# Cross attention of a perceiver layer: prologue and attention in one program, the maximum a whole pair ahead, 64-row matmuls in pairs

## The chip, the cores and the metric

The kernel runs on one core of a Trainium2 chip. The metric is the device time of one execution in microseconds (us). The engines meant below are TensorE (PE; its weight loads are PEld), VectorE (DVE), ScalarE (ACT), GpSimd (POOL) and SyncE (SP), which issues most transfers.

## The reference

One layer of three blocks, each added to the 512 x 512 state `x` after a layer norm: cross attention to a context of 8192 keys, causal self attention, and a mixture of 8 experts. The change touches the first block only:

```python
x = x + _L0_xattn_ref(_layernorm(x, axis=-1), ctx_768, Wq, Wk, Wv, Wo, bo)
...
q = x @ Wq          # 512 queries, 512 -> 16 heads of 64
k = context @ Wk    # 8192 keys,   384 -> 16 heads of 64
v = context @ Wv
sim = jnp.einsum('bhid,bhjd->bhij', q, k) * SCALE
attn = jax.nn.softmax(sim, axis=-1)
out = jnp.einsum('bhij,bhjd->bhid', attn, v)
return out @ Wo + bo
```

Products are made of fp16 halves: a value is a high half and the rest as a low half, and high x high, high x low and low x high are summed in PSUM.

## The kernel before

Four programs follow each other with a barrier between: `prologue`, `cross_attention`, `self_attention`, `experts`.

`prologue` normalises `x`, projects the queries of all 16 heads in fp32 (L254) and stores them to DRAM by pairs of heads (L214); meanwhile ACT (L218) and DVE (L234) split the context, in 16 pieces of 512 keys, into halves that stay in SBUF.

`cross_attention` goes through 8 pairs of heads, each in 4 chunks of 2048 keys (an "item"), each in 16 steps; a step is 256 keys of one head. In a step PE makes two banks of scores (L542: high halves of the keys stacked on low ones, 128 rows, against the query's high half twice; L544: 65 rows, the key's high half against the query's low half, the 65th row subtracts the maximum). ACT takes the exponential of each bank (L662, 512 columns) and makes its high half in fp16 (L684, 1024 columns); the low half is a subtraction, the first 512 columns on DVE (L769), the others on POOL (L435). PE then weighs the values (L564, L566). Between them stand the jobs of the next chunk: key projections (L502; evacuated by ACT L642 and DVE L741, one instruction per head, and POOL L457 copies the high half to a second tile), value projections (L510; ACT L647, DVE L748) and maxima (L518, then DVE L755 over 512 columns). The maximum is that of a chunk, so at the end of each chunk DVE rescales what is summed so far (L785, L792). When a pair begins, and one chunk later, ACT copies the next queries into the stacked tile (L630) and DVE makes their low half (L710). L524 transposes the maxima to a row.

Each engine's program is written out in order; `PLAN` says which jobs stand in which step, and semaphores hold an engine until its data is there. PSUM: three banks of scores, three of jobs (`work`), two of sums (`pv`). SP loads weights and queries per pair, stores the pair's result to DRAM, and at the end loads all of it back for `self_attention`, which begins with its transposes (L963).

Of the kernel before, what the change touches and what calls it, by code (L numbers as in the profile page):

```python
# [21 lines left out]
P = 128  # L22
# [13 lines left out]
CHUNK = 2048  # L36
NCHUNK = NKEY // CHUNK
KB = CHUNK // P
DUOS = KB // 2
STEPS = 2 * DUOS  # L40
KT = CHUNK // 512
# [9 lines left out]
EXP_SCALE = 1.0 / (Q_SCALE * KV_SCALE * math.sqrt(DH))  # L51

# [11 lines left out]
RING = 4  # L64
HEAD = 4

PSTEPS = NCHUNK * STEPS
KV_KEYS = 256
KV_JOBS = CHUNK // KV_KEYS
LAG = 2  # L70


def job_plan():

    steps = [[] for _ in range(STEPS)]
    k_at = [3 * (n // 2) + n % 2 for n in range(KV_JOBS)]  # L80
    v_at = [s for s in range(STEPS) if s not in k_at]
    for n in range(KV_JOBS):
        steps[k_at[n]].append((("K", n), False))
        steps[v_at[n]].append((("V", n), False))
    free = [s for s in range(2, STEPS + 2) for _ in range(2)]
    for h in range(2):
        for t in range(KT):
            for q in range(QT):
                s = next(s for s in free if s > k_at[2 * t + 1])
                free.remove(s)  # L90
                steps[s % STEPS].append((("M", h, q, t), s >= STEPS))
    steps[STEPS - 2].append((("R", 0), False))
    steps[4].append((("R", 1), True))
    for s in steps:
        s.sort(key=lambda j: j[0][0] not in "KV")
    return steps


PLAN = job_plan()
BANKS = 3  # L100
JOBS = sum(map(len, PLAN)) + 1
EARLY = [job for step in PLAN for job, late in step if not late]
LATE = sum(late for step in PLAN for _, late in step)

NUMBER = {job: n for n, (job, late) in enumerate(j for step in PLAN for j in step)}
FIRST_NUMBER = {job: LATE + n for n, job in enumerate(EARLY)}
LAST_NUMBER = {job: n for n, job in enumerate(j for step in PLAN for j, late in step if late)}
KV_ORDER = {job: n for n, job in enumerate(j for j in EARLY if j[0] in "KV")}
LAST_MAX = [("M", h, QT - 1, KT - 1) for h in range(2)]
WK_STEP = STEPS - 4  # L110
assert JOBS % BANKS == 0 and max(NUMBER, key=NUMBER.get) == EARLY[-1]
RING_S = 3
FIRST_BANKS = BANKS + RING_S
POOL_COLS = 512
# [40 lines left out]
def prologue(nc, a, dram, keep):  # L155

    with ExitStack() as ctx:
        sb = lambda name, shape, dt=F32: ctx.enter_context(nc.sbuf_tensor(name, shape, dt))
        sem = lambda name: ctx.enter_context(nc.semaphore(name))
        PIECE = 512  # L160
        NPIECE = NKEY // PIECE
        RAWS = 4
        raw = sb("ctx_raw", [P, RAWS, CT, PIECE])
        x = sb("x_in", [P, QT, D])
        xn = sb("xn", [P, QT, D])
        xnT = sb("xnT", [P, DT, T])
        wq = sb("wq", [P, DT, HX * DH])
        qout = sb("qout", [P, 2, T])
        stats = sb("stats", [P, QT, 6])
        mv = sb("mv", [P, QT, 2])  # L170
        rs = sb("rs", [P, 7, QT])
        ps = [ctx.enter_context(nc.psum_tensor(f"pp{i}", [P, 512], F32)) for i in range(4)]
        x_loaded, wq_loaded = sem("x_loaded"), sem("wq_loaded")
        q_stored = [sem("q_stored0"), sem("q_stored1")]
        raw_loaded = [sem(f"raw_loaded{i}") for i in range(RAWS)]
        ctx_hi, ctx_lo = sem("ctx_hi"), sem("ctx_lo")
        ln_step, root = sem("ln_step"), sem("root")
        turned, turned_out = sem("turned"), sem("turned_out")
        q_ready, q_out = sem("q_ready"), sem("q_out")
        ident_set = sem("ident_set")  # L180
        with nc.Block() as block:

            @block.sync
            def _(sp):
                sp.dma_start(x[:], a["x"][0].rearrange("(t p) d -> p t d", p=P)).then_inc(x_loaded, 16)
                sp.dma_start(wq[:], a["L0_xattn_Wq"].rearrange("(k p) n -> p k n", p=P)).then_inc(wq_loaded, 16)
                for n in range(NPIECE):
                    if n >= RAWS:
                        sp.wait_ge(ctx_lo, n - RAWS + 1)
                    sp.dma_start(raw[:, n % RAWS], a["ctxT"].rearrange("(k p) n -> p k n", p=P)[  # L190
                        :, :, n * PIECE:(n + 1) * PIECE]).then_inc(raw_loaded[n % RAWS], 16)

            @block.gpsimd
            def _(pool):
                nc.gpsimd.memset(keep.ident[:], 0.0).then_inc(ident_set, 1)
                nc.gpsimd.memset(keep.ident16[:], 0.0).then_inc(ident_set, 1)
                pool.wait_ge(ident_set, 2)
                for m in (keep.ident, keep.ident16):
                    nc.gpsimd.affine_select(out=m[:], in_=m[:], compare_op=ALU.not_equal, fill=1.0, base=0,
                                            pattern=[[-1, P]], channel_multiplier=1).then_inc(ident_set, 1)  # L200

            @block.scalar
            def _(act):
                act.wait_ge(ln_step, LN_VAR)
                nc.scalar.activation(rs[:, 1, :], rs[:, 0, :], ACT.Sqrt).then_inc(root, 1)

                def q_leaves(n):

                    act.wait_ge(q_ready, n + 1)
                    if n >= 2:  # L210
                        act.wait_ge(q_stored[n % 2], 16 * (n // 2))
                    nc.scalar.activation(qout[:, n % 2, :], ps[n % 4][:], ACT.Copy).then_inc(q_out, 1)
                    act.wait_ge(q_out, n + 1)
                    act.dma_start(dram.q[n], qout[:, n % 2, :]).then_inc(q_stored[n % 2], 16)  # L214

                for n in range(NPIECE):
                    act.wait_ge(raw_loaded[n % RAWS], 16 * (n // RAWS + 1))
                    nc.scalar.activation(keep.ctx[:, 0, :, n * PIECE:(n + 1) * PIECE], raw[:, n % RAWS], ACT.Copy,  # L218
                                         scale=CTX_SCALE).then_inc(ctx_hi, 1)
                    if n >= NPIECE - PAIRS:  # L220
                        q_leaves(n - NPIECE + PAIRS)
                for s in q_stored:
                    act.wait_ge(s, 16 * PAIRS // 2)

            @block.vector
            def _(dve):
                dve.wait_ge(x_loaded, 16)
                layer_norm_rows(nc, dve, x, xn, stats, mv, rs, ln_step, root)
                for t in range(DT):
                    dve.wait_ge(turned, t + 1)  # L230
                    nc.vector.tensor_copy(xnT[:, t, :], ps[t][:]).then_inc(turned_out, 1)
# [1337 lines left out]
```

## Time and profile before

| what | value |
| --- | --- |
| median of 3 runs | 2238.4 us (2238.0 to 2242.64) |
| the profiled execution's own time | 2240.55 us |
| its span | 2238.8 us |
| PE busy, share of the span | 2004.3 us, 90% |
| DVE | 1819.9 us, 81% |
| ACT | 1711.2 us, 76% |
| POOL | 1071.4 us, 48% |
| mean granted clock of PE | 0.958 |

Busy time is the sum of an engine's instructions; overlapping matmuls count once. The granted clock is 1 at 2.4 GHz and 0.5 at 1.2 GHz. The profiled execution's time is 1.75 us above its span, and 0.1% above the median of the runs. Two executions of this kernel differ by up to 0.2%.

### The profile page before, as it was taken

How to read it: one execution, taken by the hardware profiler on the slowest of the kernel's cores; microseconds unless marked ns; L12 is line 12 of the kernel's file. 1: busy time of each engine (PE TensorE's matmuls, PEld its weight loads, DVE VectorE, ACT ScalarE, POOL GpSimd, SP SyncE). 2: the span in 40 equal slices, each digit the busy share in tenths (PEclk: the TensorE clock that was granted, in tenths of full speed). 3: DMA queues.
4: the chain of work that ended last, by engine and by line, in shares of the span. 5: the costliest groups of instructions: out<-in, count | busy, mean ns of one | idle time of the engine just before them, and what ended most of it. 6: DMA issues, size and time to landing. Idle time of an engine off the chain costs nothing. (4 is left out here: it accounts for less than half of the span.)

```text
span 2238.8 us, 51744 instructions
## 1 busy us (share of the span) xinstructions
PE 2004.3 (90%) x20412; PEld 1354.0 (60%) x20412; DVE 1819.9 (81%) x3366; ACT 1711.2 (76%) x2690; POOL 1071.4 (48%) x1071
## 2 busy tenths in 40 slices
PE   6599889988998899889988998899889978777999
PEld 2366666666666676667666666667667644354444
DVE  6699889988998899889988998899889943575543
ACT  5388888888988888889888888888888871583442
POOL 0356556655665566556655665565555660020000
PEclk9899999999999999999999999999999999897999
DMA  8000000000000000000000000000000050003320
GB/s 314 25 6 2 2 2 18 2 1 10 10 2 1 18 2 2 1 18 1 2 1 18 2 2 2 18 2 2 2 6 2 2 191 3 17 2 105 112 84 19
DMA packets 30349, 57.70 MB, mean 26 GB/s; under 512 B 2968, under 2 KB 6168, under 8 KB 30112
## 3 DMA queue, kind: packets, MB, share of 16 engines
q1 hardware_dynamic: 28960, 52.35, 6.7%
q8 instruction: 160, 2.62, 0.5%
q10 hardware_dynamic: 1152, 2.10, 0.2%
q14 instruction: 77, 0.63, 0.1%
HBM read 48.15 MB, written 5.24 MB: 24 GB/s over the span
## 5 line engine op out<-in xcount | busy, mean ns | idle before, releaser
L435 POOL TENSOR_TENSOR pl<-p,ph 128x512 f16<-128x512 f32 x512 | 687.2, 1342 | 581.0 <-ACT ph L684 567.6
L662 ACT ACTIVATE p<-scores,ln_p 128x512 f32<-128x512 f32 x1024 | 694.4, 680 | 43.5 <-PE scores L544 28.9
L755 DVE TENSOR_REDUCE cmx<-work 128x1 f32<-128x512 f32 x1011 | 653.7, 682 | 7.9
L684 ACT ACTIVATE ph<-p 128x1024 f16<-128x1024 f32 x512 | 540.9, 1056 | 41.9 <-ACT p L662 0.7
L564 PE MATMUL pv<-vt,ph 128*128 128x129 f16 x4096 | 499.1, 222 | 6.0 <-POOL pl L435 2.8
L769 DVE TENSOR_TENSOR pl<-p,ph 128x512 f16<-128x512 f32 x512 | 442.9, 865 | 40.7 <-ACT ph L684 24.4
L566 PE MATMUL pv<-vt,pl 128*128 128x65 f16 x4096 | 471.1, 194 | 0.0
L566 PEld LDWEIGHTS pv<-vt,pl 128*128 128x128 f16 x4096 | 371.4, 98 | 119.6 <-issue 6.3
L564 PEld LDWEIGHTS pv<-vt,ph 128*128 128x128 f16 x4096 | 382.6, 98 | 81.2 <-DVE acc L792 9.8
L457 POOL TENSOR_TENSOR sb<-sa,ones 64x256 f16<-64x256 f16 x512 | 339.2, 662 | 134.4 <-issue 38.5
L542 PE MATMUL scores<-qa,sa 128*128 128x512 f16 x1024 | 393.6, 384 | 3.7 <-ACT p L662 2.0
L518 PE MATMUL work<-sa,qa 128*128 128x512 f16 x1011 | 390.3, 387 | 6.3 <-DVE mb L710 3.0
L544 PE MATMUL scores<-mb,sb 65*128 65x512 f16 x1024 | 394.8, 385 | 0.0
L502 PE MATMUL work<-store,w_hl 128*128 128x256 f16 x2268 | 304.3, 282 | 82.1 <-DVE sa L741 71.3
L502 PEld LDWEIGHTS work<-store,w_hl 128*128 128x128 f16 x2268 | 222.5, 100 | 183.4 <-DVE sa L741 84.8
L510 PEld LDWEIGHTS work<-w_hl,store 128*128 128x128 f16 x4536 | 271.1, 98 | 87.1 <-DVE sa L741 27.8
L510 PE MATMUL work<-w_hl,store 128*128 128x128 f16 x4536 | 296.5, 220 | 14.4 <-DVE sa L741 11.5
L741 DVE SCALAR_TENSOR_TENSOR sa<-work,sa 64x256 f16<-64x256 f32 x504 | 212.6, 422 | 51.0 <-ACT sa L642 36.9
L642 ACT ACTIVATE sa<-work 64x256 f16<-64x256 f32 x504 | 188.7, 374 | 80.5 <-PE work L502 63.2
L647 ACT ACTIVATE vt<-work 128x256 f16<-128x256 f32 x252 | 97.5, 387 | 72.6 <-PE work L510 72.3
L518 PEld LDWEIGHTS work<-sa,qa 128*128 128x128 f16 x1011 | 100.5, 99 | 73.5 <-DVE cmx L755 6.9
L542 PEld LDWEIGHTS scores<-qa,sa 128*128 128x128 f16 x1024 | 100.5, 98 | 20.9 <-ACT p L662 6.7
(189 smaller groups left out, 1689.5 us busy)
## 6 DMA issues: line engine op xcount, KB each, us to landing
ctx_raw<-in_ctxT SPq DMA_DIRECT2D x16, 768.0 KB, 7.1
store<-in_L_ffn_w_in SPq DMA_DIRECT2D x8, 1024.0 KB, 7.3
store<-in_L_ffn_w_out SPq DMA_DIRECT2D x8, 1024.0 KB, 5.5
wq<-in_L_xattn_Wq SPq DMA_DIRECT2D x1, 2048.0 KB, 10.5
q_by_pair<-qout ACTq DMA_DIRECT2D x8, 256.0 KB, 4.1
q_raw<-q_by_pair SPq DMA_DIRECT2D x8, 256.0 KB, 3.5
o_by_pair<-out SPq DMA_DIRECT2D x8, 256.0 KB, 2.0
store<-in_L_xattn_Wo SPq DMA_DIRECT2D x1, 2048.0 KB, 8.6
```

What stands on the lines that cost most here:

```text
L435: nc.gpsimd.tensor_tensor(pl[:, d % RING, cols], p32[:, d % 2, cols], ph[:, d % RING, cols], ALU.subtract).then_inc(pl_pool, 1)
L502: i = nc.tensor.matmul(W[:, 0:KV_KEYS], w_hl[:, 0, w, k, :], C[:, x, k, keys], start=(k == 0 and (w, x) == (0, 0)), stop=(k == CT - 1 and ...
L510: i = nc.tensor.matmul(W[:, b * P:(b + 1) * P], C[:, x, k, k0:k0 + P], w_hl[:, 1, w, k, :], start=(k == 0 and (x, w) == (0, 0)), stop=(k = ...
L518: i = nc.tensor.matmul(W[:], QA[:, par, h, q * P:(q + 1) * P], SA[:, par, h, kt * 512:(kt + 1) * 512], start=True, stop=True)
L542: nc.tensor.matmul(bank[:], SA[:, par, h, kb * P:(kb + 1) * P], QA[:, par, h, :], start=True, stop=False)
L544: i = nc.tensor.matmul(bank[:], SB[0:DH + 1, par, h, kb * P:(kb + 1) * P], MB[0:DH + 1, par, h, :], start=False, stop=True)
L564: nc.tensor.matmul(O[:, q // 2, o:o + VW], ph[:, at, cols], VT[:, par, kb, h, :], start=(kb == 0 and q % 2 == 0), stop=False, skip_group_c ...
L566: i = nc.tensor.matmul(O[:, q // 2, o:o + DH + 1], pl[:, at, cols], VT[:, par, kb, h, 0:DH + 1], start=False, stop=(kb == KB - 1), skip_gr ...
L662: nc.scalar.activation(p32[:, d % 2, b * T:(b + 1) * T], bank[:], ACT.Exp, bias=ln_p[:], scale=EXP_SCALE).then_inc(exp_done, 1)
L684: nc.scalar.activation(ph[:, d % RING, :], p32[:, d % 2, :], ACT.Copy).then_inc(ph_ready, 1)
L755: nc.vector.tensor_reduce(cmx[:, h, q, kt:kt + 1], W[:], X_AXIS, ALU.max).then_inc(job_free, count_of(job))
L769: nc.vector.tensor_tensor(pl[:, d % RING, cols], p32[:, d % 2, cols], ph[:, d % RING, cols], ALU.subtract).then_inc(pl_ready, 1)
```

## The change

`prologue` and `cross_attention` become one program that works in cycles. A cycle is a block of 256 keys for both heads of a pair; there are 8 x 32 = 256 of them, and 38 early cycles ahead of them that only project keys and take maxima.

- Key projections run 38 blocks ahead of the scores, maxima 35, value projections one. So the maximum over all 8192 keys of a pair is known before its first score: nothing is rescaled, and the sums of a pair stay in PSUM over all of its keys.
- Keys lie in a ring of 40 blocks with the two heads on rows 0 to 63 and 64 to 127 (`KH` high, `KL` low). Scores and maxima are matmuls of 64 rows, written in twos, one for each head, into two banks. A score is four such twos: high x high, low x high, high x low, and a constant row that subtracts the maximum. Before it was two matmuls of 128 and 65 rows for a head.
- Each ACT exponential, DVE maximum and low half now covers both heads: 1024 columns. All low halves are on POOL. Key evacuation is one instruction of 128 rows for each of ACT and DVE; the copy on POOL is gone. Both halves of the values are made by DVE.
- Weighing the values takes three matmuls of 65, 64 and 65 columns in place of two of 129 and 65.
- PSUM: three slots of two banks whose roles rotate from cycle to cycle, and two banks of sums.
- The queries are projected in 8 of the early cycles and kept in SBUF, both halves; each pair's result takes their place there. The stores to DRAM and the loads back are gone. The context's low half is made by POOL (L290 of the changed kernel) from a copy that ACT scales in place.
- The loads for `self_attention` are issued during the last pair, as the context's space comes free.

```diff
-CHUNK = 2048
...
+BLOCK = 256
...
+K_AHEAD = 38
+M_AHEAD = 35
+K_RING = 40
+V_RING = 4
+S_SLOTS = 3
+P32_RING = 3
+P_RING = 4
...
+        Q_AFTER = {1: 0, 3: 1, 6: 2, 9: 3, 12: 4, 15: 5, 18: 6, 21: 7}
+        def role(i, c):
+            return slot[(i - c) % S_SLOTS]
...
+                def scores(c, n, W):
...
+                    for h, rows in halves():
+                        nc.tensor.matmul(W[:, h, :], KH[rows, cols], Q[rows, p, 0, :], start=True, stop=False)
+                    for h, rows in halves():
+                        nc.tensor.matmul(W[:, h, :], KL[rows, cols], Q[rows, p, 0, :], start=False, stop=False)
+                    for h, rows in halves():
+                        nc.tensor.matmul(W[:, h, :], KH[rows, cols], Q[rows, p, 1, :], start=False, stop=False)
+                    for h, rows in halves():
+                        i = nc.tensor.matmul(W[:, h, :], ONE[rows, :], MR[rows, p % 2, :], start=False, stop=True)
...
+                def cycle(c):
...
+                        scores(c, 0, role(0, c))
...
+                        scores(c, 1, role(1, c))
+                    if has_m(c):
+                        pe.wait_ge(k_lo, min(c + K_AHEAD, BLOCKS))
+                        pe.wait_ge(v_done, c + 1)
+                        maxima(2 * (c + M_AHEAD), role(2, c))
+                        pe.wait_ge(exp_done, 2 * c + 1)
+                        maxima(2 * (c + M_AHEAD) + 1, role(0, c))
+                    if c >= 2:
+                        weigh(2 * c - 3)
+                    if j != 1 and 1 <= c <= BLOCKS:
+                        weigh(2 * c - 2)
...
+                    if has_k(c) or has_v(c):
+                        pe.wait_ge(exp_done, 2 * c + 2)
+                    if has_k(c):
+                        project_keys(c + K_AHEAD, role(1, c)[:, 0])
+                    if has_v(c):
+                        project_values(c + 1, role(1, c)[:, 1])
...
+                for k in range(2 * BLOCKS):
+                    pool.wait_ge(ph_ready, k + 1)
+                    nc.gpsimd.tensor_tensor(PL[:, k % P_RING], p32[:, k % P32_RING], ph[:, k % P_RING],
+                                            ALU.subtract).then_inc(pl_ready, 1)
...
+                def cycle(c):
+                    exp(2 * c, role(0, c))
+                    exp(2 * c + 1, role(1, c))
+                    probabilities_high(2 * c)
+                    if has_k(c):
+                        keys_high(c + K_AHEAD, role(1, c)[:, 0])
+                    probabilities_high(2 * c + 1)
+                    weights_high(c)
```

PE's order where the change matters most, in the middle of the program. Before, scores, one job and the weighing of a step follow each other (`work` is the bank of a job, `pv` the sums):

```order
L564 MATMUL pv<-vt,ph 128x129
L566 MATMUL pv<-vt,pl 128x65
L524 MATMUL work<-ident,m 1x128 x4
L542 MATMUL scores<-qa,sa 128x512
L544 MATMUL scores<-mb,sb 128x512
L510 MATMUL work<-w_hl,store 128x128 x18
L542 MATMUL scores<-qa,sa 128x512
L544 MATMUL scores<-mb,sb 128x512
L518 MATMUL work<-sa,qa 128x512
L564 MATMUL pv<-vt,ph 128x129
L566 MATMUL pv<-vt,pl 128x65
```

Now a cycle's two slots of scores and two of maxima stand together, ten twos of 64-row matmuls in a row (`store` is the context, `queries_then_o` the queries, slots are numbered):

```order
L314 MATMUL slot1<-store,w_hl 128x256 x9
L326 MATMUL slot1<-w_hl,store 128x128 x18
L347 MATMUL slot2<-queries_then_o,k_high 128x512 x2
L349 MATMUL slot2<-queries_then_o,k_low 128x512 x2
L351 MATMUL slot2<-queries_then_o,k_high 128x512 x2
L353 MATMUL slot2<-max_rows,unit_rows 128x512 x2
L347 MATMUL slot0<-queries_then_o,k_high 128x512 x2
L349 MATMUL slot0<-queries_then_o,k_low 128x512 x2
L351 MATMUL slot0<-queries_then_o,k_high 128x512 x2
L353 MATMUL slot0<-max_rows,unit_rows 128x512 x2
L337 MATMUL slot1<-k_high,queries_then_o 128x512 x2
L337 MATMUL slot2<-k_high,queries_then_o 128x512 x2
```

Behind them come 48 matmuls of the weighing, and the next projections. The scores of 256 keys of two heads were 8 matmuls of 512 columns and are 16; the maxima were 4 and are 4.

DVE's order in the middle of the program, before (L755 takes a maximum over 512 columns, L769 is a low half, L741 and L748 are evacuations):

```order
L755 TENSOR_REDUCE cmx<-work 128x1 x2
L769 TENSOR_TENSOR pl<-p,ph 128x512
L748 SCALAR_TENSOR_TENSOR vt<-work,vt 128x4x64
L755 TENSOR_REDUCE cmx<-work 128x1 x2
L762 TENSOR_SCALAR mb<-work 1x512
L769 TENSOR_TENSOR pl<-p,ph 128x512
```

and now, one cycle and the next one's first row (`k_low` is the low half of the keys, L600 the maximum over 512 columns of each of two heads):

```order
L591 TENSOR_SCALAR vt<-slot 128x4x64
L593 SCALAR_TENSOR_TENSOR vt<-slot,vt 128x4x64
L600 TENSOR_REDUCE cmx<-slot 128x2 x2
L573 SCALAR_TENSOR_TENSOR k_low<-slot,k_high 128x256
L591 TENSOR_SCALAR vt<-slot 128x4x64
```

The low halves of the probabilities left DVE; its instructions read PSUM alone or PSUM and one tile.

## Rows read from the trace of the kernel before

**Rows 1.** Scores to last weighing: length, PE, PEld, DVE, ACT, POOL busy, clock, DMA

```profile
103.60:1835.00 1731.40, 1601.30 (x18184) 1139.84 (x18184) 1544.22 (x2888) 1499.16 (x2402) 1024.65 (x1022) 0.97 0.03 11
```

**Rows 2.** The same columns for one pair of heads in the middle

```profile
984.00:1202.00 218.00, 202.35 (x2304) 144.74 (x2304) 197.02 (x369) 188.68 (x305) 129.02 (x130) 0.98 0.02 6
```

**Rows 3.** Waits, 200 to 1700 us: who for whom, total, times, longest

```profile
PEld work L502 <- DVE sa L741: 78.2, 28, 5.4
...
DVE mb L710 <- ACT qa L630: 55.3, 14, 4.0
```

**Rows 4.** Timeline of PE, two stretches of a step: start, duration, instruction

```profile
1002.78 1.17 PE L510 MATMUL work<-w_hl,store 128*128 128x128 f16 x18
1003.79 0.38 PE L542 MATMUL scores<-qa,sa 128*128 128x512 f16 x1
1004.01 0.38 PE L544 MATMUL scores<-mb,sb 65*128 65x512 f16 x1
...
1004.50 0.19 PE L566 MATMUL pv<-vt,pl 128*128 128x65 f16 x1
1004.53 0.22 PE L564 MATMUL pv<-vt,ph 128*128 128x129 f16 x1
...
1005.79 1.15 PE L502 MATMUL work<-store,w_hl 128*128 128x256 f16 x9
1006.77 0.38 PE L542 MATMUL scores<-qa,sa 128*128 128x512 f16 x1
```

**Rows 5.** Timeline of PE around a matmul with one column of weights

```profile
1791.04 0.19 PE L566 MATMUL pv<-vt,pl 128*128 128x65 f16 x1
1791.16 0.38 PE L524 MATMUL work<-ident,m 128*1 128x128 f16 x4
1791.48 0.39 PE L542 MATMUL scores<-qa,sa 128*128 128x512 f16 x1
```

**Rows 6.** Groups of instructions: busy us, mean ns of one, idle before

```profile
L662 ACT ACTIVATE p<-scores,ln_p 128x512 f32<-128x512 f32 x1024 | 694.4, 680 | 43.5 <-PE scores L544 28.9 <-POOL pl L435 6.8
L435 POOL TENSOR_TENSOR pl<-p,ph 128x512 f16<-128x512 f32 x512 | 687.2, 1342 | 581.0 <-ACT ph L684 567.6 <-POOL sb L457 12.5
L755 DVE TENSOR_REDUCE cmx<-work 128x1 f32<-128x512 f32 x1011 | 653.7, 682 | 7.9
L684 ACT ACTIVATE ph<-p 128x1024 f16<-128x1024 f32 x512 | 540.9, 1056 | 41.9 <-ACT p L662 0.7 <-PE pv L566 0.7
...
L748 DVE SCALAR_TENSOR_TENSOR vt<-work,vt 128x256 f16<-128x256 f32 x252 | 104.6, 415 | 5.4 <-ACT vt L647 5.3
...
L542 PEld LDWEIGHTS scores<-qa,sa 128*128 128x128 f16 x1024 | 100.5, 98 | 20.9 <-ACT p L662 6.7 <-DVE vt L748 2.2 <-issue 0.3
...
L647 ACT ACTIVATE vt<-work 128x256 f16<-128x256 f32 x252 | 97.5, 387 | 72.6 <-PE work L510 72.3
...
L254 PE MATMUL pp<-xnT,wq 128*128 128x512 f32 x64 | 30.1, 632 | 2.5 <-ACT qout L212 1.6 <-DVE xnT L231 0.9
...
L218 ACT ACTIVATE store<-ctx_raw 128x1536 f16<-128x1536 f32 x16 | 23.7, 1483 | 15.0 <-DMA ctx_raw<-in_ctxT 12.5 <-ACT qout L212 2.4
...
L1198 DVE TENSOR_REDUCE mx<-bank 128x1 f32<-128x256 f32 x16 | 6.6, 415 | 0.0
```

**Rows 7.** Single lines of POOL: duration ns min/median/max, first and last start

```profile
L435 POOL TENSOR_TENSOR pl<-p,ph x512: 1152/1158/1677, 110.5 to 1832.7; 128x512 f16<-128x512 f32 x171
...
L477 POOL TENSOR_TENSOR out<-acc,rec x16: 612/612/613, 337.1 to 1837.6; 128x256 f32<-128x256 f32 x16
```

**Rows 8.** Timeline of the prologue: the layer norm's last step

```profile
10.73 1.92 DVE L146 TENSOR_SCALAR xn<-x_in,mv,rs 128x512 f32<-128x512 f32 x4
```

**Rows 9.** Single lines: scores, last weighing and self attention's first transposes, as in rows 7

```profile
L542 PE MATMUL scores<-qa,sa x1024: 376/379/635, 103.6 to 1828.6; 128*128 128x512 f16 x171
...
L566 PE MATMUL pv<-vt,pl x4096: 190/193/263, 118.4 to 1835.0; 128*128 128x65 f16 x196
...
L963 PE MATMUL bank<-ident,store x32: 272/320/445, 1841.0 to 1846.1; 128*128 128x128 f32 x32
```

More of the change, by code:

```diff
@@ L62 @@
 H_SCALE = 16.0
[L64 to L114, printed above, removed]
 def one_of(n):
@@ L173, in prologue @@
[L173 to L180, printed above, removed]
+        C, Q, o_all = keep.ctx, keep.q, keep.o_all
@@ new lines, in cross_attention @@
+        cm = sb("cm", [P, 2 * QT])
+        m16 = sb("m16", [P, 2 * QT], F16)
+        rec = sb("rec", [P, 2, QT])
+        stats, mv, rs = sb("stats", [P, QT, 6]), sb("mv", [P, QT, 2]), sb("rs", [P, 7, QT])
+        slot = [ctx.enter_context(nc.psum_tensor(f"slot{i}", [P, 2, 512], F32)) for i in range(S_SLOTS)]
+        O = ctx.enter_context(nc.psum_tensor("pv", [P, 2, 512], F32))
+        O_view = O[:, :, 0:QT * (DH + 1)].rearrange("p h (q n) -> p h q n", n=DH + 1)
+        x = p32[:, 0:2].rearrange("p a (b n) -> p (a b) n", n=D)
@@ new lines, in has_v, with has_m, has_s, has_r @@
+        def has_v(c):
+            return 0 <= c + 1 < BLOCKS
+        def has_m(c):
+            return 0 <= c + M_AHEAD < BLOCKS
+        def has_s(c):
+            return 0 <= c < BLOCKS
+        def has_r(c):
+            return c % NBLOCK == NBLOCK - 2 and 0 <= c + 2 < BLOCKS
+        def has_o(c):
+            return c % NBLOCK == 1 and c > NBLOCK
+        def k_cols(g, width=BLOCK):
+            at = g % K_RING * BLOCK
+            return slice(at, at + width)
+        def early_bank(g, queries):
+            return (g + sum(k < g for k in Q_AFTER) + queries) % 2
@@ L181, in prologue, with halves @@
+        def halves():
+            return [(h, slice(h * DH, (h + 1) * DH)) for h in range(2)]
         with nc.Block() as block:
@@ new lines, in _, with free @@
+                load_w(1, 0)
+                for b in range(3, NBLOCK):
+                    if b >= LOADS:
+                        sp.wait_ge(ctx_hi, b - LOADS + 1)
+                    load_ctx(b)
+                for p in range(1, PAIRS):
+                    for n in range(2):
+                        sp.wait_ge(w_split[n], p)
+                        load_w(n, p)
+                k, into = keep, keep.loaded
+                def free(floats):
+                    sp.wait_ge(v_filled, BLOCKS - NBLOCK + -(-floats // (CT * BLOCK)))
@@ L200, in _ @@
                                             pattern=[[-1, P]], channel_multiplier=1).then_inc(ident_set, 1)
+                nc.gpsimd.memset(ONE[:], 0.0).then_inc(consts_set, 1)
+                nc.gpsimd.memset(MR[:], 0.0).then_inc(consts_set, 1)
+                nc.gpsimd.memset(VT[:, :, :, DH:DH + 1], KV_SCALE).then_inc(consts_set, 1)
+                pool.wait_ge(consts_set, 3)
+                for _, rows in halves():
+                    nc.gpsimd.memset(ONE[rows.start:rows.start + 1], M_UNIT).then_inc(consts_set, 1)
@@ L698, in _ @@
+                for c in range(FIRST, 0):
+                    early_cycle(c)
+                for c in range(0, BLOCKS):
+                    cycle(c)
             @block.vector
@@ L843, in rope_constants @@
+                w_low(0, 0)
+                dve.wait_ge(x_loaded, 16)
+                layer_norm_rows(nc, dve, x, x, stats, mv, rs, ln_step, root)
+                for c in range(FIRST, 0):
+                    early_cycle(c)
+                for c in range(0, LAST + 1):
+                    cycle(c)
 def rope_constants():
```

930 lines of the change are left out of this document (355 added, 575 removed).

## The prediction

> **What bounds the kernel now.** The busy times by stretch come first, because the change touches one stretch. From the first score at 103.6 us to the last weighing at 1835.0 us [rows 9] it holds 1731.4 us of the span of 2238.8 [rows 1], 77%. Ahead of it lie the prologue and the first chunk's jobs; from self attention's first transposes at 1841.0 us [rows 9] to the end are 397.8 us that the change leaves as they are.
>
> Seven equal stretches of 218.4 us (218 or 219 us each, one shown) are the pairs of heads. In one PE is busy 202.35 us (93%), DVE 197.0 (90%), ACT 188.7 (87%), POOL 129.0 (59%) [rows 2]. A pair has 32 times 256 keys, so 256 keys of both heads cost 218.4 / 32 = 6.83 us. That is the number to beat: call it the cycle. No engine is alone in front; a gain on one only helps if PE, DVE and ACT all fall below it.
>
> The waits add the other thing to see: PE stands behind DVE's key evacuation for 78.2 us in 28 waits, and DVE behind ACT's query copies for 55.3 us in 14 (two a pair, 4 us each) [rows 3]. Copying queries in the middle of the pipeline empties it. The change has no such copies after its early cycles.
>
> **PE's part of the new cycle.** Since matmuls overlap, I count from start to start, not by duration. One of 512 columns takes 0.22 us (1003.79 to 1004.01), 2.4 GHz over 512 columns, so 0.216; 65 columns take 0.03, 129 take 0.06; nine of the key projection 0.98 (1005.79 to 1006.77), eighteen of the value projection 1.01 [rows 4]. Weight loads are hidden throughout, even behind 65 columns.
> - Scores: 16 matmuls of 512 columns in 8 twos. Nothing in the trace shows two matmuls on different halves of the rows, so their price is bounded from both sides: a two costs one matmul (0.216) or two (0.43). I take 0.216: rows 0 to 63 and 64 to 127 share neither weights nor bank. 8 x 0.216 = 1.73.
> - Maxima: 2 twos, 0.43.
> - Weighing: 48 matmuls of 64 or 65 columns at 0.03, 1.44. (Before, 16 times 0.09, the same.)
> - Projections: 0.98 + 1.01 = 1.99, as before.
>
> Sum 5.59 us. If twos are concurrent PE has less to do than now; the old count is 8 + 4 matmuls of 512 columns (2.59), 1.44 and 1.99: 6.02.
>
> Two additions. First, the shape of the array changes twice a cycle, from full to half rows and back. The nearest rows are those of the maximum's transposes, with one column of weights: the gap ahead is 0.12 where 0.03 is usual, and four matmuls of 128 columns take 0.32 where eighteen take 1.01, that is 0.22 for four [rows 5, 4]. So both changes together cost 0.19. Bounds: nothing, and twice the tail of a matmul (0.38 - 0.22 = 0.16), 0.32. I take the row. The Trainium skill (TensorEngine Tiling (Array Packing), "Key Properties") says that a change of tiling mode drains TensorE; read as a full tail at each change it gives 0.32, 0.13 more a cycle, some 29 us more over 221 cycles. The trace's 0.19 is nearer to half of that.
>
> Second, the second slot of maxima goes into the bank pair of the first scores and waits for their exponential. ACT costs 680 ns for 512 columns, and 512 more columns add (1483 - 1056) = 427 ns [rows 6]: 1.11 us for 1024, at most 2 x 0.68 = 1.36. From the first score: stream 0.86, tail 0.16, exponential 1.11, handover about 0.05 = 2.18; PE is there at 1.73 + 0.22 = 1.95. It waits 0.23 (0 to 0.5). **The cycle is 5.59 + 0.19 + 0.23 = 6.0 us**, if no other engine is slower:
> - ACT: 2 x 1.11 + 2 x 1.056 + 0.39 for the keys = 4.7.
> - DVE: a maximum over 1024 columns is 682 + 2 x (682 - 415) = 1216 ns [rows 6]; two, and three evacuations at 0.415, are 3.7. It loses the low halves, the rescaling and all row copies.
> - POOL: 256 columns 612 ns, 512 columns 1158 (median) [rows 7], so 1024 cost 1158 + 1092 = 2250 ns; two are 4.5. At the mean of 1342 [rows 6], which I read as collisions with DVE's low halves that now go, 5.4. Either hides behind 6.0, barely the second.
>
> Walking the waits of one cycle from its first score: exponentials end at 2.2 and 3.3, high halves at 4.4 and (behind the key evacuation at 5.2 to 5.6) 6.7; POOL's low halves end at 6.7 and 9.0; PE needs the first at 9.5, in the next cycle. DVE's evacuation of the values ends 0.9 into the next cycle, the maxima at 3.3 and 4.5 of their own, ahead of the scores at 6.0. Each is covered by at least 0.5 us; ACT and POOL run one cycle behind PE and the rings of 3 and 4 allow it. Queries, rows and weights per pair lie in this slack.
>
> **The ends.** In the last 35 cycles there are no maxima, and hardly any keys: PE 1.73 + 1.44 + 1.01 + 0.19 = 4.4, ACT 4.3, POOL 4.5. I take 4.6 (5.4 with POOL's mean).
>
> The early part is what the change adds. DVE limits it: two maxima and an evacuation, 2.85 us in each of 35 cycles, 100 us; PE needs 1.4, ACT and POOL about 2 for context and keys. The first comes at about 25 us: the layer norm ends at 12.7 [rows 8] and now queues behind a weight half and two context blocks (+2), then transposes (4), the first queries and two keys (6). Queries cost PE 30.1 / 8 = 3.8 us each [rows 6], more than a cycle's slack, so each of the other seven adds about 2 us: 14. Scores start at 25 + 100 + 14, about 140 us (130 to 155), where before they start at 103.6 [rows 9].
>
> At the end 6 us for the last low half and weighing, 2 for the barrier; before the way from the last weighing to the transposes took 6.0 with the store and load of the result. Loads for self attention are issued some 30 cycles ahead and hide.
>
> **The sum.** 140 + 221 x 6.0 (1326) + 35 x 4.6 (161) + 8 + 397.8 = 2033, with the 1.75 us around the span 2035, against the profiled 2240.55; the median is 0.1% lower. So 206 us or 9% faster: 221 cycles gain 0.83 each (183), the last 35 gain 2.2 each (78), the start loses 36, and the rest is the ends and rounding.
>
> **Rivals.**
> - *Twos run one behind the other* (slower). The change doesn't do what it says: 10 twos at +0.216 are 2.16 a cycle; PE's wait for the exponential vanishes: 5.59 + 2.16 + 0.19 = 7.94, late cycles 6.1. 140 + 1755 + 213 + 8 + 398 + 2 = 2516. For it: no row shows concurrency, and 65 rows cost as much as 128 [rows 4]. It decides from a cycle of 6.93 us, so from 0.09 us lost for each two: less than half of the full loss.
> - *Weight loads come out in the open.* A load takes 98 ns [rows 6] and is hidden while the array is used whole. If with half rows it must wait until the matmul on its rows is over, each two costs 0.31, the cycle 6.98, late ones 5.2: 140 + 1543 + 182 + 408 = 2273, slower by 1.4%. The Trainium skill (TensorE: Matmul & The Clock Gate, "The mechanism") says that loads overlap running matmuls only when the row group differs; in a chain of twos the next load goes to rows still in use. The hidden loads of [rows 4] speak against so strict a reading, as those rows are in use too.
> - *POOL becomes the bound.* At its slowest, 1677 ns for 512 columns [rows 7], a cycle is 6.7 and late ones as long: 140 + 1481 + 235 + 410 = 2266. Its collisions should go with L769.
> - *The clock halves.* Granted clock is 0.97 over the stretch [rows 1] and falls where PE idles; with 0.4 us idle in 6 it should stay. If half rows or 65 columns brought it to 1.2 GHz, the cycle would be above 11 us and the time above 3200.
>
> **Chances.** Concurrent as worked out 0.74; one behind the other 0.12; loads in the open 0.06; POOL 0.04; clock 0.02; another wait 0.02. The first case alone spans 1930 (no switch cost, no wait, start at 130) to 2165 (switch 0.32, wait 0.5, cycle 6.4, start 150, late cycles 5.4). The range reaches on to about break-even, 1945 to 2250. Differences under 0.2% can't be told from none. Faster 0.80, same 0.01, slower 0.19.
>
> **What will show it.** In PE's timeline the two matmuls of a two start within some 10 ns of each other and the next two 0.22 later (right), or each starts 0.22 behind the last (wrong). A pair takes 192 us, not 218. POOL's 1024 columns take 2.25 us, ACT's exponential 1.11, DVE's maximum 1.22. The first score starts near 140 us, DVE busy before it. The waits list PE behind the exponential, 0.2 us a cycle. I am wrong by tens of us if the early part is not DVE's, or PE's clock is low there; by hundreds only if the twos don't overlap.

## The result, and the profile after

| | before | after |
| --- | --- | --- |
| median | 2239.02 us (2238.0 to 2242.64, 4 runs) | 2083.68 us (2083.09 to 2086.07, 4 runs) |
| ratio | 1 | 0.9306, 95% interval 0.9289 to 0.9322 |
| span | 2238.8 us | 2084.3 us |
| mean granted clock | 0.958 | 0.973 |

The change makes the kernel 155 us or 6.9% faster. The forecast was 2035 us: the sign is right, the forecast is 49 us too low, and the measured time is inside its range of 1945 to 2250 us, which reached on to no gain at all. Of the 206 us forecast, three quarters came.

The busy times of the whole execution, from the page of the changed kernel:

```profile
PE 1938.7 (93%) x26364; PEld 1291.2 (62%) x26364; DVE 1202.6 (58%) x1758; ACT 1312.4 (63%) x1603; POOL 1172.1 (56%) x576
```

DVE fell from 81% to 58% and ACT from 76% to 63%: PE now stands alone in front. The windows show it by stage (columns as in [rows 1]): the early cycles, 194 us in the middle of the scores, and their last 195 us, from 1524 us on without maxima.

```profile
25.00:145.00 120.00, 92.83 (x551) 48.68 (x549) 99.59 (x120) 63.30 (x103) 46.19 (x28) 0.97 0.24 72
...
900.00:1094.00 194.00, 187.95 (x2955) 133.33 (x2951) 119.95 (x164) 131.42 (x157) 131.80 (x62) 0.99 0.02 4
...
1485.00:1680.00 195.00, 193.50 (x3518) 138.34 (x3512) 57.18 (x108) 162.20 (x172) 175.86 (x84) 1.00 0.14 45
```

The middle one answers to [rows 2], and is not full: 6 of 194 us have PE idle. Now one cycle in PE's timeline (start, duration, instruction), which answers to [rows 4]:

```profile
1002.60 0.39 PE L347 MATMUL slot<-queries_then_o,k_high 64*128 64x512 f16 x2
1002.82 0.38 PE L349 MATMUL slot<-queries_then_o,k_low 64*128 64x512 f16 x2
...
1004.12 0.38 PE L353 MATMUL slot<-max_rows,unit_rows 64*128 64x512 f16 x2
1004.33 0.81 PE L337 MATMUL slot<-k_high,queries_then_o 64*128 64x512 f16 x4
1005.08 0.20 PE L377 MATMUL pv<-vt,ph 128*128 128x65 f16 x1
...
1006.56 1.14 PE L314 MATMUL slot<-store,w_hl 128*128 128x256 f16 x9
...
1008.64 0.39 PE L347 MATMUL slot<-queries_then_o,k_high 64*128 64x512 f16 x2
```

Two matmuls ("x2", 0.39 us together) start as one and the next two follow 0.22 us later: the halves of the array work at once. From 1002.60 to 1008.64 the cycle is 6.04 us: scores 1.73; two slots of maxima and the gap behind them 0.75; weighing 1.48; projections 0.98 and 1.10.

The groups (as in [rows 6]: busy us, mean ns of one, idle before) give the size of each 1024-column instruction:

```profile
L294 POOL TENSOR_TENSOR pl<-p,ph 128x1024 f16<-128x1024 f32 x512 | 1089.2, 2131 | 476.1 <-ACT ph L534 476.1
L600 DVE TENSOR_REDUCE cmx<-slot 128x2 f32<-128x1024 f32 x512 | 603.7, 1221 | 251.9 <-PE slot L337 251.9
L534 ACT ACTIVATE ph<-p 128x1024 f16<-128x1024 f32 x512 | 535.5, 1054 | 0.0
L527 ACT ACTIVATE p<-slot 128x1024 f32<-128x1024 f32 x512 | 496.4, 1021 | 167.3 <-PE slot L353 167.3
```

Forecast were 2250, 1216, 1056 and 1110 ns. So where are the missing 49 us? The waits (total us, times, longest) point to it:

```profile
PEld slot L337 <- ACT p L527: 111.0, 208, 0.5
...
PEld slot L337 <- DVE k_low L573: 37.5, 13, 2.9
...
DVE w_hl L559 <- ACT w_hl L482: 35.2, 14, 4.0
```

The first is the foreseen one, of half a us a cycle as the records count it; on PE's starts it is the 0.21 by which a cycle exceeds its work. The two below are new: 13 times each in the cycles, of 2.9 and 2.4 us (the 14th of the last row, with its 4.0, stands at the start of the program). Measured from score to score, most cycles are 6.04 us, but 13 of them are 8.4 or 9.8 to 10.0, 43 us more in all, at the 14th and the 22nd cycle of a pair. All engines in one of them (223 us):

```profile
222.01 1.05 ACT L534 ACTIVATE ph<-p 128x1024 f16<-128x1024 f32 x1
...
222.96 0.51 ACT L482 ACTIVATE w_hl<-w_raw 128x384 f16<-128x384 f32 x1
...
223.14 2.13 POOL L294 TENSOR_TENSOR pl<-p,ph 128x1024 f16<-128x1024 f32 x1 [0.38 <-ACT ph L534]
...
223.50 2.17 DVE L559 SCALAR_TENSOR_TENSOR w_hl<-w_raw,w_hl 128x384 f16<-128x384 f32 x1 [2.40 <-ACT w_hl L482]
...
225.60 0.41 DVE L573 SCALAR_TENSOR_TENSOR k_low<-slot,k_high 128x256 f16<-128x256 f32 x1
225.93 0.41 DVE L591 TENSOR_SCALAR vt<-slot 128x256 f16<-128x256 f32 x1
226.38 0.42 DVE L593 SCALAR_TENSOR_TENSOR vt<-slot,vt 128x256 f16<-128x256 f32 x1
...
226.95 0.61 PE L337 MATMUL slot<-k_high,queries_then_o 64*128 64x512 f16 x4 [2.42 <-DVE vt L593]
```

Twice a pair the weights of a later pair are split: ACT makes the high half as the last job of its cycle, behind both high halves of the probabilities; DVE makes the low half as the last of its own. But ACT's cycle ends much later than DVE's. DVE stands 2.40 us at L559, then L559 itself takes 2.17 us; only then come the evacuations of keys and values, for which PE's next maxima wait.

Why 8.4 us in one such cycle and 9.8 to 10.0 in another? In all of them PE stands 2.4 us; what differs is the clock that it was granted behind it. Two stretches of that kind, in the long cycles at 223 and at 273 us (columns as in [rows 1], the clock is third from the end):

```profile
227.50:231.00 3.50, 3.50 (x77) 3.35 (x75) 2.66 (x3) 0.85 (x2) 1.30 (x1) 1.00 0.03 9
277.40:280.60 3.20, 2.92 (x40) 2.12 (x41) 2.40 (x3) 0.00 (x0) 2.12 (x1) 0.50 0.22 66
```

Five of the 13 cycles kept a clock of 1.00 and took 8.42 us, 2.4 more than the others. In eight it was 0.50 (1.2 GHz) behind the wait, and they took about 1.5 us more still. So of the 43 us, 31 are the wait and 12 the clock that fell after it.

### The profile page after: what moved, and what is told of

Its sections match the earlier page's. It is cut to its first block and busy times, and to the rows that moved or that the text cites. A ratio compares the mean times of both kernels' runs of the same rounds, so it can differ in the third digit from the quotient of the medians.

```text
span 2084.3 us, 59712 instructions
## 1 busy us (share of the span) xinstructions
PE 1938.7 (93%) x26364; PEld 1291.2 (62%) x26364; DVE 1202.6 (58%) x1758; ACT 1312.4 (63%) x1603; POOL 1172.1 (56%) x576
## 5 line engine op out<-in xcount | busy, mean ns | idle before, releaser
L294 POOL TENSOR_TENSOR pl<-p,ph 128x1024 f16<-128x1024 f32 x512 | 1089.2, 2131 | 476.1 <-ACT ph L534 476.1
L600 DVE TENSOR_REDUCE cmx<-slot 128x2 f32<-128x1024 f32 x512 | 603.7, 1221 | 251.9 <-PE slot L337 251.9
L527 ACT ACTIVATE p<-slot 128x1024 f32<-128x1024 f32 x512 | 496.4, 1021 | 167.3 <-PE slot L353 167.3
L377 PEld LDWEIGHTS pv<-vt,ph 128*128 128x128 f16 x4096 | 378.5, 97 | 71.3 <-issue 52.5
L377 PE MATMUL pv<-vt,ph 128*128 128x65 f16 x4096 | 413.6, 195 | 3.0 <-POOL pl L294 3.0
L379 PE MATMUL pv<-vt,ph 128*128 128x64 f16 x4096 | 412.0, 196 | 0.0
L379 PEld LDWEIGHTS pv<-vt,ph 128*128 128x128 f16 x4096 | 382.6, 98 | 0.0
L326 PE MATMUL slot<-w_hl,store 128*128 128x128 f16 x4608 | 299.6, 219 | 0.3 <-ACT p L527 0.3
L326 PEld LDWEIGHTS slot<-w_hl,store 128*128 128x128 f16 x4608 | 276.9, 98 | 5.8 <-ACT p L527 0.5
L314 PE MATMUL slot<-store,w_hl 128*128 128x256 f16 x1962 | 253.1, 275 | 1.0 <-ACT p L527 1.0
L337 PE MATMUL slot<-k_high,queries_then_o 64*128 64x512 f16 x1024 | 194.2, 384 | 57.3 <-DVE vt L593 31.5
L347 PE MATMUL slot<-queries_then_o,k_high 64*128 64x512 f16 x1024 | 196.9, 381 | 0.4 <-DVE max_rows L619 0.4
L353 PE MATMUL slot<-max_rows,unit_rows 64*128 64x512 f16 x1024 | 194.2, 376 | 0.0
L349 PE MATMUL slot<-queries_then_o,k_low 64*128 64x512 f16 x1024 | 194.2, 376 | 0.0
L351 PE MATMUL slot<-queries_then_o,k_high 64*128 64x512 f16 x1024 | 194.2, 376 | 0.0
```

Of the source, the lines that this page charges most:

```text
L294: nc.gpsimd.tensor_tensor(PL[:, k % P_RING], p32[:, k % P32_RING], ph[:, k % P_RING], ALU.subtract).then_inc(pl_ready, 1)
L314: i = nc.tensor.matmul(W[:, 0:BLOCK], w_hl[:, p % 2, 0, w, k, :], C[:, b, z, k, :], start=(k == 0 and (w, z) == (0, 0)), stop=(k == CT - 1 ...
L326: i = nc.tensor.matmul(W[:, n * P:(n + 1) * P], C[:, b, z, k, n * P:(n + 1) * P], w_hl[:, p % 2, 1, w, k, :], start=(k == 0 and (z, w) == ...
L337: i = nc.tensor.matmul(W[:, h, :], Q[rows, p, 0, q * P:(q + 1) * P], KH[rows, k_cols(p * NBLOCK + 2 * g, 2 * BLOCK)], start=True, stop=True)
L347: nc.tensor.matmul(W[:, h, :], KH[rows, cols], Q[rows, p, 0, :], start=True, stop=False)
L349: nc.tensor.matmul(W[:, h, :], KL[rows, cols], Q[rows, p, 0, :], start=False, stop=False)
```

## The experiments

Every ratio below is to the kernel before, run on the same chip. In expectations and results "the changed kernel" is the one above.

### ACT's weight split moved to the start of its cycle

```diff
                 def cycle(c):
+                    weights_high(c)
                     exp(2 * c, role(0, c))
...
                     probabilities_high(2 * c + 1)
-                    weights_high(c)
```

> The changed kernel with ScalarE's two weight splits of a pair (L482) moved from the end of their cycle to its start, ahead of the exponentials, so that VectorE no longer waits for them. Theory: in 13 of the 221 cycles VectorE waits about 2.4 us for this split and its own half then takes about 2 us, so the values of the next block are late and TensorE stands 2.4 or 3.9 us; with the split ready the half ends about 2.4 us earlier and the evacuations stay inside VectorE's slack. Those cycles come down to 6.04 to 7 us, the time to about 2050 us (2040 to 2062). Rival: the collision with GpSimd (about 2 us where the half takes 0.55 alone) is what makes them late, the wait is hidden: no more than 10 us gained, 2074 or above.

Measured: 2042.87 us (2042.59 to 2043.03), ratio 0.9113 (0.9098 to 0.9129), as expected, and 41 us faster than the changed kernel (by the two ratios 43). All 13 long cycles are now 6.04 us, DVE no longer waits at L559, and the granted clock stays at 1.00 there. The same place in this kernel:

```profile
221.04 2.13 POOL L294 TENSOR_TENSOR pl<-p,ph 128x1024 f16<-128x1024 f32 x1 [1.40 <-ACT ph L534]
```

```profile
221.44 2.15 DVE L559 SCALAR_TENSOR_TENSOR w_hl<-w_raw,w_hl 128x384 f16<-128x384 f32 x1
```

L559 still takes 2.15 us beside POOL, but some 2.4 us earlier in its cycle, and it costs nothing. To take out the wait alone is enough; no run took out the slow instruction alone.

### DVE's low half a cycle later

```diff
-                    weights_low(c)
+                    weights_low(c - 1 if c > 0 else c)
```

> The changed kernel with VectorE's half of the weight split one cycle later in its order, ScalarE as it was. Theory (VectorE's wait for ScalarE makes TensorE stand): no wait any more, the same as with ScalarE's half early, 2040 to 2062 us. Rival (the collision with GpSimd): the half still takes about 2 us and the long cycles stay, 2074 or above.

Measured: 2042.91 us (2041.22 to 2044.92), ratio 0.9116 (0.9101 to 0.9131). The remedy from the other side gives the same time, and L559 takes 2.15 us here too, so the 41 us belong to the order of the two engines' lists.

### Scores written head by head

```diff
                     for h, rows in halves():
                         nc.tensor.matmul(W[:, h, :], KH[rows, cols], Q[rows, p, 0, :], start=True, stop=False)
-                    for h, rows in halves():
                         nc.tensor.matmul(W[:, h, :], KL[rows, cols], Q[rows, p, 0, :], start=False, stop=False)
-                    for h, rows in halves():
...
```

> The changed kernel with the eight matmuls of a slot of scores written head by head, four on rows 0 to 63 and then four on rows 64 to 127, in place of in twos; maxima stay in twos. Theory (the two halves of the rows work at once only when neighbours in the order lie on different ones): a slot then takes seven matmuls of 0.216 us in place of four, the cycle grows by 1.1 to 1.3 us and loses the 0.2 us wait for the exponential: 6.9 to 7.15 us, late cycles 5.5; time 2300 to 2350 us, slower than the kernel before. Rival (the engine finds the concurrency itself, or it comes from somewhere else): within 10 us of the changed kernel's 2084.

Measured: 2092.51 us (2089.56 to 2095.18), ratio 0.9331 (0.9315 to 0.9346); a cycle is 6.07 us. My expectation was wrong and its rival right: the time is 9 us from that of the changed kernel. The matmuls are written L347, L348, L349, L350 for one head and then the same for the other. They start like this:

```profile
1010.15 0.40 PE L347 MATMUL slot<-queries_then_o,k_high 64*128 64x512 f16 x2
1010.38 0.39 PE L348 MATMUL slot<-queries_then_o,k_low 64*128 64x512 f16 x2
1010.60 0.39 PE L349 MATMUL slot<-queries_then_o,k_high 64*128 64x512 f16 x2
```

The second head's first matmul starts with the first head's first, ahead of three matmuls written before it. So this run did not price the concurrency; the next two did.

### Scores of both heads on one half of the rows

```diff
                 def scores(c, n, W):
...
-                    for h, rows in halves():
+                    for h, rows in ((0, slice(0, DH)), (1, slice(0, DH))):
```

> Scores and maxima of both heads read rows 0 to 63 of keys, queries and maximum row; everything else, the number, shape and order of the instructions too, is as in the changed kernel. The second head's scores are thus those of the first: that part of the computation is wrong. It prices the concurrency itself. My theory, since the head by head kernel did not serialise: what makes two matmuls one is that they sit on different halves of the rows. Then each of the ten twos of a cycle costs 0.43 us in place of 0.216, the cycle is 5.59 + 2.16 + 0.18 = 7.93 us in place of 6.04, PE's wait for the exponential is gone, late cycles are 6.1 in place of 4.41, and the time is about 2084 + 221 x 1.89 + 35 x 1.7 = 2560 us (2520 to 2600), 14% slower than the kernel before. Rival: the weight loads, hidden so far, come out in the open when each follows a matmul on the same half: each of the 20 loads adds up to 0.1 us, the cycle is near 9.9 and the time near 3000. Second rival: two banks are enough for matmuls of 64 rows to overlap, whatever the rows: the time stays at 2084.

The kernel that ran changed the eight twos of scores, not the two of maxima of which the expectation also speaks. The other three loops of `scores` are changed like the one shown. For eight twos the same working gives 6.04 + 1.73 - 0.21 = 7.56 us a cycle.

Measured: 2447.68 us (2446.6 to 2452.28), ratio 1.0932 (1.0913 to 1.095), slower than the kernel before. The cycle is 7.55 us, cycles without maxima 6.14 in place of 4.41, which is 1.73 more. By these sizes alone the time would be 2084 + 221 x 1.52 + 35 x 1.73 = 2480 us; it is 33 less because the 13 long cycles lose 0.9 us each here (8.42 against 7.55), 11 in all in place of 43. PE's timeline, and the first loads of L349 in that of the weight loads:

```profile
1005.40 0.60 PE L347 MATMUL slot<-queries_then_o,k_high 64*128 64x512 f16 x2
1005.84 0.59 PE L349 MATMUL slot<-queries_then_o,k_low 64*128 64x512 f16 x2
...
1008.00 0.59 PE L351 MATMUL slot<-queries_then_o,k_high 64*128 64x512 f16 x2
1008.22 0.39 PE L337 MATMUL slot<-k_high,queries_then_o 64*128 64x512 f16 x1
1008.43 0.38 PE L353 MATMUL slot<-max_rows,unit_rows 64*128 64x512 f16 x1
```

```profile
1005.62 0.31 PEld L349 LDWEIGHTS slot<-queries_then_o,k_low 64*128 64x128 f16 x2
```

Two things are to be read. A two on one half takes 0.43 to 0.44 us (1005.40 to 1005.84), so it is the different rows that make two matmuls one. And nothing is added for loads: L349's first weights load from 1005.62, while the second L347 streams on the same rows, and the matmuls keep their 0.216. The Trainium skill (TensorE: Matmul & The Clock Gate, "The mechanism") says that a load overlaps a running matmul only when the row group differs; the same section also lets a load go ahead when it goes to the background weight buffer. Read as strictly as the rival read it, the first would have put each load in the open, and the measurement decides against it. The last two rows show again a start out of written order: a maximum (L337) starts ahead of the L353 written before it.

### Maxima on the same half too

The same edit in `maxima`; now all ten twos of a cycle lie on rows 0 to 63.

> The run before this one (one row half) changed the scores alone: its maxima still lay on both halves. Here the maxima of both heads read rows 0 to 63 too, so all ten twos of a cycle are on one half; the second head's maxima and scores are the first's, so that part of the computation is wrong. With the scores alone the cycle measured 7.55 us, 6.04 + 1.73 less the 0.22 of PE's wait for the exponential. Theory (a two costs 0.43 us on one half, and matmuls on different halves may start out of their written order): two more serial twos give 7.55 + 0.43 = 7.98 us, 0.43 more, if the second head's maxima cost nothing there beside the scores, and late cycles stay as they were: 2447.7 + 221 x 0.43 = 2543 us (2530 to 2555). Rival: PE takes matmuls strictly in written order; then the maxima's twos cost 0.216 each there as here, and the same 0.43 us are added, but in the run with the scores alone the trace must show each maximum behind the last score, and a two of maxima starting together.

Measured: 2552.72 us (2547.45 to 2560.16), ratio 1.1409 (1.1381 to 1.1438), a cycle 7.98 us, 0.43 more than in the run above. With all matmuls on one half they start in written order:

```profile
1009.84 0.59 PE L353 MATMUL slot<-max_rows,unit_rows 64*128 64x512 f16 x2
1010.27 0.59 PE L337 MATMUL slot<-k_high,queries_then_o 64*128 64x512 f16 x2
```

This is the rival "twos run one behind the other" of the prediction, made real: it priced the cycle at 7.94 and the late ones at 6.1 us, measured are 7.98 and 6.14.

### The second maxima behind the first weighing

```diff
                         maxima(2 * (c + M_AHEAD), role(2, c))
-                        pe.wait_ge(exp_done, 2 * c + 1)
-                        maxima(2 * (c + M_AHEAD) + 1, role(0, c))
                     if c >= 2:
                         weigh(2 * c - 3)
+                    if has_m(c):
+                        pe.wait_ge(exp_done, 2 * c + 1)
+                        maxima(2 * (c + M_AHEAD) + 1, role(0, c))
```

> The changed kernel with the second slot of maxima behind the first weighing in place of ahead of it, so that the exponential it waits for is long done; the array's shape then changes four times a cycle in place of two. Theory of the row (0.09 us for each change): 0.19 more for two changes, 0.2 less for the wait: cycle 6.0 to 6.05 us, time 2075 to 2090 us. Rival (each change costs a matmul's whole tail, 0.16 us): the cycle grows by 0.12 us, time 2105 to 2115 us.

Measured: 2087.27 us (2084.63 to 2091.72), ratio 0.9316 (0.93 to 0.9331). The cycle stays at 6.04 us (1002.43 to 1008.47 in the trace). Its timeline has four changes of shape in place of two, and no wait for the exponential:

```profile
1004.17 0.38 PE L337 MATMUL slot<-k_high,queries_then_o 64*128 64x512 f16 x2
1004.48 0.20 PE L377 MATMUL pv<-vt,ph 128*128 128x65 f16 x1
...
1005.32 0.39 PE L337 MATMUL slot<-k_high,queries_then_o 64*128 64x512 f16 x2
1005.64 0.20 PE L377 MATMUL pv<-vt,ph 128*128 128x65 f16 x1
```

From L337 to the weighing are 0.31 and 0.32 us, 0.22 of them the two itself: 0.09 to 0.10 for each change. The wait of 0.21 us is gone and two more changes have come: even. At 0.16 a change, a full tail, the two more would have cost 0.32 and the wait given back 0.21: 0.11 us a cycle, 24 in all. Measured are 4 us more by the medians, with the cycle unchanged.

### Query projections with one of four matmuls

```diff
-                    for k in range(DT):
+                    for k in range(1):
                         i = nc.tensor.matmul(W, wq[k // 2][:, k % 2, p * P:(p + 1) * P], xnT[:, k, :],
```

> The changed kernel with one of the four fp32 matmuls of each query projection; the other three are left out, so the queries are wrong. Everything behind the projections, ACT's and DVE's halves of the queries too, is as before. Theory: each of the seven query projections in the early cycles adds 2.5 us because PE's 3.8 us don't fit its slack in a cycle that DVE sets at 2.59. At 0.95 us they fit and what is left is DVE's low half (about 0.7): the seven cost 5 in place of 17.5, the first one 3 less, the first score comes 15 us earlier (130 in place of 145), and the time is 2068 (2064 to 2073). Rival: what is paid is the turn of the banks (keys and queries share two, and each waits for the other's evacuation), not the matmuls: then at most 5 us go and the time is 2079 or more.

Measured: 2069.69 us (2068.36 to 2071.49), ratio 0.9236 (0.922 to 0.9251), and the first score at 129.5 in place of 145.1 us. In the changed kernel PE and then DVE show what one projection does there:

```profile
50.45 1.16 PE L314 MATMUL pv<-store,w_hl 128*128 128x256 f16 x9
51.50 1.98 PE L302 MATMUL pv<-pl,k_high 128*128 128x512 f32 x4
53.32 1.88 PE L302 MATMUL pv<-pl,k_low 128*128 128x512 f32 x4
55.13 0.61 PE L337 MATMUL slot<-k_high,queries_then_o 64*128 64x512 f16 x4
```

```profile
51.36 2.35 DVE L600 TENSOR_REDUCE cmx<-slot 128x2 f32<-128x1024 f32 x2
53.62 0.41 DVE L573 SCALAR_TENSOR_TENSOR k_low<-pv,k_high 128x256 f16<-128x256 f32 x1
55.87 0.69 DVE L580 SCALAR_TENSOR_TENSOR queries_then_o<-pv,queries_then_o 128x512 f16<-128x512 f32 x1 [1.83 <-ACT queries_then_o L503]
```

DVE sets the pace at 2.59 us a cycle until PE's 3.6 us of projection keep the queries, and the next maxima behind them, from it; it stands 1.83 us and then has 0.6 more to do. With a quarter of the matmuls such a cycle takes 3.19 us, where it took 5.11. It is PE's lump that costs, not the turn of the banks.

### Both edits together: weights early, projections in three steps

Beside the lines shown, `weights_high` moves as in the first experiment, and keys and queries get a bank of their own in the early cycles.

```diff
+        Q_STEPS = ((0, 3), (3, 6), (6, 8))
...
+                    for n in range(*steps):
+                        k, cols = n % DT, slice(n // DT * 2 * P, (n // DT + 1) * 2 * P)
...
+                        pe.wait_ge(k_lo, g if g < 24 else g - 1)
...
+                    if 3 <= g < 24:
+                        if g % 3 == 0:
+                            pe.wait_ge(q_lo, g // 3)
+                        project_queries(g // 3, O[:, 0], Q_STEPS[g % 3])
```

> The changed kernel with ACT's split of the pair's weights ahead of the exponentials (as in the run of that name, 2042.9 us) and with the query projections of pairs 1 to 7 cut into eight matmuls of 256 columns each, spread over three early cycles (3, 3 and 2 of them); keys then use one bank and queries the other until all queries are done. PE then has 1.4 + 1.42 us in such a cycle, DVE 2.59. Theory: PE's lump of 3.8 us was what broke DVE's rhythm; now the seven cost 0.25 x 2 + 0.7 each, 8 in place of 17.5, and the time is 2034 (2029 to 2038). Rival: with one bank for the keys PE waits for their evacuation in each early cycle and the gain is lost: 2043 or more.

Measured: 2030.38 us (2027.45 to 2033.2), ratio 0.9066 (0.9051 to 0.9082), the fastest kernel here: 12 us below the first experiment and 53 below the changed kernel. Three early cycles with a projection take 8.95 us, where they took 10.29; the first score stands at 132.4 us.

### The kernel before, with half of its query copies

```diff
-                    if nxt is not None and nxt < 2 and d == 0:
+                    if nxt == 0 and d == 0:
...
-                        q_high(pair + 1 if nxt == 0 else pair, nxt)
+                        q_high(pair + 1, (pair + 1) % 2)
```

> The kernel before with the next queries' high half copied by ACT once a pair in place of twice; DVE still makes their low half twice. It tells what the query copies in the middle of the pipeline cost before. Theory: each of the 14 stalls of 4 us between DVE and ACT empties the pipeline; half of them gone gives 30 to 40 us in the worst case of full exposure, less where the other half-copy still stops DVE: 2200 to 2225. Rival: DVE's standing is hidden by what PE has in its banks, and the time stays within 5 us of 2239.

Measured: 2210.53 us (2209.11 to 2210.82), ratio 0.9865 (0.9848 to 0.9881), 30.7 us less than the kernel before beside it. The wait of [rows 3] has halved, from 55.3 us in 14:

```profile
DVE mb L711 <- ACT qa L630: 27.7, 7, 4.0
```

27.6 us of DVE's waiting went and 30.7 us of time. The wait is not all that went: ACT has 20 us less to copy (L630), and the places between 200 and 1700 us where PE's granted clock was 0.50 are 7 in place of 14. So 30.7 us is the price of seven copies with all that follows from them; the run doesn't part the three. The other seven were not taken out; at the same price the copies cost some 60 us before (an estimate, twice the 30.7).

## Why the prediction was right, and where it was wrong

- **Twos cost one matmul**: right. 0.216 from two to two; put on one half of the rows they cost 0.43, and the kernel would be 9% to 14% slower than before. The gain hangs on this. It was a choice between two bounds, with 0.74 against 0.12, for which no row of the kernel before spoke.
- **The sum on PE**, 5.59 us: right within 0.04 (the weighing took 1.48, not 1.44).
- **Change of shape** 0.19 for both: measured 0.09 to 0.11 each, and confirmed by the run with four of them. **Wait for the exponential** 0.23: 0.21, in part by luck: the exponential took 1.02 us, not 1.11, and the hand-overs on both sides of it 0.10, not 0.05. **The cycle** of 6.0 is 6.04, which is 9 us over 221 cycles.
- **ACT, DVE and POOL hidden**: right for what every cycle does. POOL took 2131 ns, not 2250; it sets the late cycles (4.41 us, two low halves and a gap of 0.19), forecast 4.6.
- **"Queries, rows and weights per pair lie in this slack"**: the step that failed, and with it 43 of the 51.5 us that the span is above the forecast. I had counted the weights' work, 0.5 us on each engine, against the slack of a cycle, and not where it stands in each engine's list. DVE's place comes about 2.4 us before ACT's. My own walk of the cycle had both times in it: ACT's second high half at 6.7, DVE's last maximum at 4.5. Thirteen stalls cost 43 us in the profiled execution, and the time fell by 41 when they were taken out. The rows of the maximum add 0.65 us to one cycle a pair and 1.16 to the last pair's, 5 us in all; no run tried these.
- **The clock stays**: right for the ordinary cycles (0.99 in the middle), wrong behind the stalls: 12 of the 43 us are the clock that fell to 0.50 in eight of them.
- **The early part**, about 140 us: it took 145.1, and the nearness hides errors of both signs. The cycles were faster than forecast (2.59, not 2.85: the two maxima overlap, 2.35 us), the first of them came at about 30 us, not 25, and each of the seven later projections cost 2.5 to 3.0, not 2. The last stretch, 136.4 to 145.1 us, took 8.7: the rows of the maximum (1.36 us) stand in DVE's way there, and behind 2.1 us in which PE stood its granted clock fell, so that nine matmuls of a key projection took 1.89 and 2.10 us where they take 1.16:

```profile
139.00:142.00 3.00, 1.24 (x6) 0.31 (x6) 2.49 (x4) 0.38 (x1) 0.00 (x0) 0.50 0.00 0
```

- **The ends and the rest**: from the first transposes at 1686.5 us to the end are again 397.8 us.
- **Where the gain comes from**: 183 + 78 - 36 is 225, not 206, and the 19 between are more than ends and rounding. The last pair of the kernel before took 196 us, not 218 (from 1639 to 1835 us), so the cycle of 6.83 gives the old stretch some 20 us too many. The forecast time does not rest on it.

In the profiled execution the miss adds up. Its span of 2084.3 us is 51.5 above the forecast's 2032.8: 5 at the first score, 43 for the stalls, 9.5 for the cycle, 4 for the rows of the maximum in six of these cycles, less 4 for five shorter cycles at both ends of the 221 (5.1 to 5.9 us) and less 6 for the cycles behind them and the end.

Of the rivals, neither POOL nor the loads came true, and the clock only in the small way told above.

## What to carry to other kernels

Work that is small against an engine's slack still stops it when the other engine's part stands later in that engine's list: for each job that two engines share, compare the places in the two lists, at the time when each gets there, before it is called hidden. Such a stall can cost more than it lasts: PE's clock can be lower behind it, as in eight of thirteen here. In a pipeline bound by one engine, a lump larger than the slack of a cycle is best cut into pieces below it, as the projections were. Matmuls of 64 rows that lie on different halves of the rows cost half each here; this can't be read off the number of instructions, and where it holds it decides the sign.

## What the runs showed of the hardware

- **Start order.** Matmuls on different halves of the rows start out of written order: a matmul started 13 ns behind the one four places ahead of it, with three of the other half still to come. On one half they kept their order. The Trainium skill (TensorE: Matmul & The Clock Gate, "The mechanism") calls matmuls strict in order, in start and in end; for the start the two runs above show otherwise, the ends in the trace are modelled. A semaphore that waits for the last written matmul of two halves is therefore not proved safe by its place alone; no run here tested that.
- **DVE behind POOL.** DVE's L559 reads two operands from SBUF. It took 0.55 us alone (at 87.38 us) and 2.15 to 2.17 when POOL's subtraction was already running, ending 0.40 us after it (223.14 + 2.13 = 225.27, and 225.67). Started ahead of POOL, it was not slowed:

```profile
111.35 1.81 POOL L290 TENSOR_TENSOR store<-store 128x768 f16<-128x768 f32 x1 [1.36 <-ACT store L492]
```

```profile
111.11 0.55 DVE L559 SCALAR_TENSOR_TENSOR w_hl<-w_raw,w_hl 128x384 f16<-128x384 f32 x1
```

POOL's instruction took 1.81 us there, where its median is 1.64. The Trainium skill (SBUF — State Buffer, "SBUF: two separate sides") has the two share a pair of ports that the first to start holds for its whole instruction; the trace agrees on who is slowed in both orders. How long is another matter: POOL lost some 0.17 us, while DVE held on for 0.31 behind POOL's start. DVE's other instructions, with PSUM and one tile from SBUF, kept their 0.41 us beside POOL.
- **Change of shape.** Going from 64-row to 128-row matmuls or back cost 0.09 to 0.11 us each time, less than a matmul's tail of 0.16.
- **The clock behind a stall.** PE stood 2.4 us in each of the 13 long cycles. Behind it the granted clock was 0.50 in eight of them and stayed at 1.00 in five; it stayed at 1.00 at these places when the stall was taken out. What parts the eight from the five no run here shows.
